# Reciprocal squared norms spread by one-pass products of a rounded part and its rest, first images on other queues, and parts reordered

## What was changed

The reciprocal norm is squared as before. ScalarE then copies it times a 0/1 column (stat_low) into a float32r tile, so that the upper 16 rows of each group of 32 hold the rounded value and the others zero; VectorE subtracts this from the squared value, so that, once written as float32r, the lower 16 rows hold the value rounded and the upper 16 its rest. The sums of the amplitudes are made in both rows, and the selector adds both. GpSimd copies the selector once into a float32r tile. The first half of image 0 is loaded by the SyncE queue ahead of the weights, and the first half of image 1 by GpSimd's queue. On TensorE nine filler products stand at the start instead of six, amplify 0 comes before center 0 4, and two steps of the second mixture of experts move to before turn_all 0; on VectorE the folding of the batch-norm constants comes first.

```diff
     "PE": """
-        unread 6, center 0 0, center 0 1, root 0 0, center 0 2, center 0 3, spread 0 0, root 0 1, center 0 4, amplify 0, center 0 5, spread 0 1, spread 0 2,
+        unread 9, center 0 0, center 0 1, root 0 0, center 0 2, center 0 3, spread 0 0, root 0 1, amplify 0, center 0 4, center 0 5, spread 0 1, spread 0 2,
...
-        spread 4 0, spread 4 1, warm 2 1, spread 4 2, mix 1, logits 0 0, logits 0 1, mix 1, logits 0 2, mix 5, turn_all 0, mix 1, spread 3 3, spread 3 4, mix 1,
+        spread 4 0, spread 4 1, warm 2 1, spread 4 2, mix 1, logits 0 0, logits 0 1, mix 1, logits 0 2, mix 7, turn_all 0, spread 3 3, spread 3 4,
...
     "ACT": """
-        constants, moments 0 0, root 0 0, moments 0 1, moments 0 2, moments 0 3, root 0 1, moments 0 4, amplify 0, moments 0 5, root 0 2, amplify 1, amplify 2,
+        constants, moments 0 0, root 0 0, moments 0 1, moments 0 2, moments 0 3, root 0 1, amplify 0, moments 0 4, moments 0 5, root 0 2, amplify 1, amplify 2,
...
     "DVE": """
-        root 0 0, constants, spread 0 0, root 0 1, spread 0 1, spread 0 2, l1 0, root 0 2, shifted 0, shifted 1, shifted 2, shifted 3, spread 0 3, spread 0 4,
-        l1 1, shifted 4, shifted 5, spread 0 5, shifted 6, shifted 7, shifted 8, shifted 9, spread_l1 0, l1 2, shifted 10, shifted 11, shifted 12, shifted 13,
+        constants, root 0 0, spread 0 0, root 0 1, spread 0 1, spread 0 2, l1 0, root 0 2, shifted 0, shifted 1, shifted 2, shifted 3, spread 0 3, spread 0 4,
+        l1 1, shifted 4, shifted 5, spread 0 5, shifted 6, shifted 7, l1_split 0, shifted 8, shifted 9, l1_split 1, spread_l1 0, l1 2, shifted 10, shifted 11, shifted 12, shifted 13,
...
-        shifted 25, fc 0, fc 1, l1 4, shifted 26, shifted 27, shifted 28, shifted 29, shifted 30, shifted 31, shifted 32, spread_l1 2, spread_l1 3, shifted 33,
-        shifted 34, shifted 35, shifted 36, shifted 37, fc 2, shifted 38, shifted 39, shifted 40, l1 5, shifted 41, shifted 42, shifted 43, shifted 44,
-        shifted 45, shifted 46, shifted 47, root 1 0, fc 3, spread_l1 4, spread 1 0, spread_l1 5, spread 1 1, spread 1 2, fc 4, fc 5, center_w2, root 1 1, root 1 2,
+        shifted 25, fc 0, l1_split 2, fc 1, l1_split 3, l1 4, shifted 26, shifted 27, shifted 28, shifted 29, shifted 30, shifted 31, shifted 32, spread_l1 2, spread_l1 3, shifted 33,
+        shifted 34, shifted 35, shifted 36, shifted 37, fc 2, shifted 38, shifted 39, shifted 40, l1 5, shifted 41, shifted 42, shifted 43, shifted 44, l1_split 4,
+        shifted 45, shifted 46, l1_split 5, shifted 47, root 1 0, fc 3, spread_l1 4, spread 1 0, spread_l1 5, spread 1 1, spread 1 2, fc 4, fc 5, center_w2, root 1 1, root 1 2,
...
+        rl1high = sb("rl1high", [32 * PIECES, PIECE], F32R)
+        rl1rows = sb("rl1rows", [32 * PIECES, 2, PIECE], F32R)
+        half_sel = sb("half_sel", [32 * PIECES, PIECES, 128], F32R)
...
-        filled, still, first_x = sem("filled"), sem("still"), sem("first_x")
+        filled, still, second_x = sem("filled"), sem("still"), sem("second_x")
...
+        l1_high, l1_rows, half_done = sem("l1_high"), sem("l1_rows"), sem("half_done")
...
         @block.sync
...
+            sp.dma_start(X[0:64, 0:PIX], xv[0, 0]).then_inc(x_in[0], 16)
...
-            for p in range(1, PAIRS):
+            sp.dma_start(early[:, at_e["stat_rows"][0]:at_e["l1_sum"][0]], early_in[:, at_e["stat_rows"][0]:at_e["l1_sum"][0]]).then_inc(rows_ld, 16)
+            for p in range(2, PAIRS):
...
-                if p == 1:
-                    sp.dma_start(early[:, at_e["stat_rows"][0]:at_e["l1_sum"][0]], early_in[:, at_e["stat_rows"][0]:at_e["l1_sum"][0]]).then_inc(rows_ld, 16)
...
-                        pe.wait_ge(x_in[p], 32 if p else 16)
-                    pe.wait_ge(first_x, 16)
+                        pe.wait_ge(x_in[p], 16 if p == 1 else 32)
+                    if images_for(c) > 1:
+                        pe.wait_ge(second_x, 16)
...
             def spread_l1(c):
...
-                pe.wait_ge(l1_sq, c + 1)
+                pe.wait_ge(l1_rows, c + 1)
...
+                    pe.wait_ge(half_done, 1)
...
-                sel = E("half_rows").rearrange("p (k m) -> p k m", k=PIECES)
                 for k in range(PIECES):
-                    mm = pe.matmul(PS[:, FC_BANK[c % 2], k * PIECE:(k + 1) * PIECE], sel[:, k], rl1sq[:, c % 2, :], start=True, stop=True,
+                    mm = pe.matmul(PS[:, FC_BANK[c % 2], k * PIECE:(k + 1) * PIECE], half_sel[:, k], rl1rows[:, c % 2, :], start=True, stop=True,
...
             def l1(c):
...
+                act.wait_ge(l1_sq, c + 1)
+                if c > 0:
+                    act.wait_ge(l1_rows, c)
+                act.activation(rl1high[:, :], rl1sq[:, c % 2, :], ACT.Copy, scale=E("stat_low")).then_inc(l1_high, 1)
...
         @block.gpsimd
...
-            pool.dma_start(X[0:64, 0:PIX], xv[0, 0]).then_inc(first_x, 16)
+            pool.dma_start(X[0:64, PIX:2 * PIX], xv[1, 0]).then_inc(second_x, 16)
...
+            pool.wait_ge(sel_done, GCH)
+            pool.wait_ge(early_ld, 16)
+            pool.tensor_copy(half_sel[:, :, :], E("half_rows").rearrange("p (k m) -> p k m", k=PIECES)).then_inc(half_done, 1)
...
+            def l1_split(c):
+                ve.wait_ge(l1_high, c + 1)
+                if c > 1:
+                    ve.wait_ge(l1_bc, c - 1)
+                ve.tensor_tensor(rl1rows[:, c % 2, :], rl1sq[:, c % 2, :], rl1high[:, :].bitcast(F32), ALU.subtract).then_inc(l1_rows, 1)
...
-                    "l1": l1, "shifted": shifted, "spread_l1": spread_l1, "fc": fc,
+                    "l1": l1, "l1_split": l1_split, "shifted": shifted, "spread_l1": spread_l1, "fc": fc,
...
     for k in range(PIECES):
-        l1_sum[:, k, k] = MID / 128
+        l1_sum[:, k, k] = l1_sum[:, k, 16 + k] = MID / 128
         for half in range(2):
-            half_rows[k, half, k, half, :] = 1
+            half_rows[k, half, k, half, :] = half_rows[k, 16 + half, k, half, :] = 1
```

## The program it belongs to

```python
x = jnp.einsum('bchw,oc->bohw', x0, w11)          # 64 -> 32 channels
x = jax.nn.relu(_bn(x, g1, b1, m1, v1))
l1 = jnp.sum(jnp.abs(x), axis=1, keepdims=True)
x = x / jnp.maximum(l1, L1_EPS)
gram = x[:, iu0] * x[:, iu1]                      # all pairs of 32 channels
y = jnp.einsum('bphw,op->bohw', gram, w12)
y = jax.nn.relu(_bn(y, g2, b2, m2, v2))
cat = jnp.concatenate((y, x0), axis=1)
return jnp.einsum('bchw,oc->bohw', cat, wfc) + bfc[None, :, None, None]
```

## Where the time went without the edit

| | before |
|---|---|
| median of 3 runs | 288.39 us (288.17 to 289.09) |
| the profiled execution's own time | 287.14 us |
| its span | 285.3 us |
| TensorE busy (MATMUL) | 269.7 us, 95% |
| VectorE busy | 156.7 us, 55% |
| ScalarE busy | 142.0 us, 50% |
| GpSimd busy | 33.3 us, 12% |
| granted TensorE clock, mean | 0.999 |

### Its profile

One profiled execution on the slowest core, in us unless ns is written; L12 is line 12 of the kernel. 1 busy time (PEld: TensorE's weight loads), 2 busy tenths in 40 slices (PEclk: granted clock), 3 DMA queues, 4 the chain that ended last, 5 costly groups with the idle time before them and its releaser, 6 DMA issues.

```text
span 285.3 us, 6450 instructions
## 1 busy us (share of the span) xinstructions
PE 269.7 (95%) x2474; PEld 139.5 (49%) x2474; DVE 156.7 (55%) x357; ACT 142.0 (50%) x225; POOL 33.3 (12%) x74
## 2 busy tenths in 40 slices
PE   5899999999889898999899999999999999999993
PEld 4464444346665446757355434533344444444672
DVE  3676887787753385556635148473344444444444
ACT  3642242524358665046612355265555566666672
POOL 6224546400025200000000000000000000000000
PEclk9999999999999999999999999999999999999999
DMA  7716768770000000000008980000966900800010
GB/s 189 287 48 180 217 201 227 205 267 0 0 2 1 2 1 2 2 0 2 0 20 203 209 173 1 2 0 14 191 142 142 192 0 2 177 10 2 0 39 22
DMA packets 11566, 24.09 MB, mean 84 GB/s; under 512 B 2192, under 2 KB 4400, under 8 KB 11408
## 3 DMA queue, kind: packets, MB, share of 16 engines
q1 hardware_dynamic: 9808, 19.19, 27.2%
q0 software_dynamic: 1328, 3.84, 5.4%
q10 hardware_dynamic: 400, 0.66, 0.8%
HBM read 14.73 MB, written 1.33 MB: 56 GB/s over the span
## 4 chain that ended last, share of the span: by engine, by line
PE 82%; DVE 9%; ACT 3%; issue 3%; DMA 2%; DVEq 1%; ACTq 0%; POOLq 0%
PE PS L803 21%; PE PS L780 21%; PE PS L735 6%; PE PS L610 6%; PE PS L506 4%; PE PS L562 3%; PE PS L540 3%; PE PS L708 2%; PE PS L690 2%; PE PS L627 2%; PE PS L599 2%; PE PS L575 2%; DMA X<-x_in 2%; PE PS L634 2%; PE PS L749 2%
## 5 line engine op out<-in xcount | busy, mean ns | idle before, releaser
L780 PE MATMUL PS<-N,late 64*64 64x512 f32 (+1 forms) x640 | 70.8, 550 | 0.0
L942 ACT ACTIVATE amp<-PS,late 128x1024 f32<-128x1024 f32 (+1 forms) x40 | 39.0, 1025 | 32.2 <-PE PS L780 32.2
L942 ACT ACTIVATE h<-PS,late 128x1024 f32<-128x1024 f32 (+1 forms) x40 | 39.2, 1025 | 31.8 <-PE PS L780 31.8
L780 PEld LDWEIGHTS PS<-N,late 64*64 64x64 f32 x640 | 26.1, 133 | 32.5 <-issue 31.5
L803 PE MATMUL PS<-amp,late 64*64 64x512 f32 (+1 forms) x320 | 35.3, 549 | 0.0
L803 PE MATMUL PS<-h,late 64*64 64x512 f32 (+1 forms) x320 | 35.0, 548 | 0.0
L1297 DVE SCALAR_TENSOR_TENSOR D<-PS,late,moved 128x512 f32<-128x512 f32 (+1 forms) x24 | 14.8, 657 | 28.5 <-PE PS L803 23.0
L1297 DVE SCALAR_TENSOR_TENSOR D<-PS,late,gB_odd 128x512 f32<-128x512 f32 x16 | 11.3, 747 | 28.9 <-PE PS L803 28.9
L1303 DVE TENSOR_TENSOR X<-D,X 128x512 f32<-128x512 f32 (+1 forms) x40 | 25.3, 633 | 2.1
L407 POOL DMA_DIRECT2D moved<-amp x40 | 19.7, 497 | 26.7 <-DMA moved<-amp 13.3
L844 ACT ACTIVATE Q<-PS 128x384 f32<-128x384 f32 x24 | 11.6, 488 | 21.4 <-PE PS L506 21.3
(11 more groups left out here) (151 smaller groups left out, 290.2 us busy)
## 6 DMA issues: line engine op xcount, KB each, us to landing
gB_odd<-gates_hbm SPq DMA_DIRECT2D x4, 1024.0 KB, 13.6
moved<-amp SPq DMA_DIRECT2D x40, 96.0 KB, 3.2
moved<-amp POOLq DMA_DIRECT2D x35, 96.0 KB, 2.9
moved<-gates_hbm SPq DMA_DIRECT2D x4, 512.0 KB, 7.3
moved<-gates_hbm SPq DMA_DIRECT2D x2, 1024.0 KB, 9.7
late<-late_in SPq DMA_DIRECT2D x1, 1852.0 KB, 7.5
moved<-gates_hbm SPq DMA_DIRECT2D x4, 256.0 KB, 5.4
mix<-mix_in SPq DMA_DIRECT2D x1, 897.0 KB, 9.3
```

What stands on the lines that cost most here:

```text
L780: mm = pe.matmul(PS[64 * r:64 * r + 64, 2 * ring(n) + half, 0:w], L("w1")[rows, u:u + 64], N[rows, a:a + w], start=True, stop=True, skip_g ...
L942: act.activation(h2[n // 2 % 2][:, 2 * (n % 2):2 * (n % 2) + 2, 0:w], pair(ring(n), w), ACT.Gelu, bias=L("b1")[:, BLOCKS * g + b:BLOCKS * ...
```

## On the chip

Change in run time: -0.38%.

The changed kernel takes 287.64 us as the median of 22 runs, where the kernel before takes 288.60 us; the ratio is 0.9962 with a 95% interval of 0.9948 to 0.9975. That is 1.1 us less (288.6 x 0.0038), between 0.7 and 1.5 us, where 2.3 us less had been forecast.

What follows compares the result with a forecast made beforehand. TensorE was taken to bound the kernel where the change acts. From 288.4 us, 3.3 us off for the spreads, 1.3 us back for the longer path and 0.3 us off at the start gave 286.1 us, range 284.5 to 288.1 us.

Steps and rivals of the forecast that it cites:

- The price of the new products: Spread of the reciprocal norm on TensorE: four 96-column products take at most 0.42 us per chunk, against 0.96 us before.
- The step that failed: Spreads of the reciprocal norm: 0.54 us less TensorE time in each of six chunks, 3.3 us in all.
- VectorE's products stand on the chain around 60.95 us: VectorE has idle time, but its queue is in order and its products are themselves on the chain there.
- The path: Extra ScalarE pass and VectorE subtraction per chunk, about 0.28 and 0.29 us; 1.3 us taken back, first pair gaining least.
- The rival that every spread would stall by 0.8 us, to 290 us: Split value comes late at the spreads; TensorE, then VectorE stall some 0.8 us per chunk, about 290 us; slower: chance 0.09.
- The start: First centring's wait for its image: half leaves on a queue issuing 0.5 us earlier, but nine fillers; 0.3 us gained.
- The moved expert steps: Moving the expert blocks only reorders a full TensorE; counted as nothing.

## Looking back

### Why the prediction missed by half

The forecast had the right direction and the wrong size: 2.3 us less, where 1.1 us less was measured.

- **The price of the new products was nearly right.** They were reckoned at 0.42 us per chunk instead of 0.96 us. With the copy and the subtraction taken out, so that in this stage nothing but the products changed, TensorE passed the first two spreads in 1.02 us instead of 1.96 us: 0.51 us per chunk instead of 0.98 us, so 0.47 us saved where 0.54 us had been booked.
- **The step that failed: 0.54 us of TensorE in each of six chunks, 3.3 us in all, were booked as time of the kernel.** With copy and subtraction taken out altogether, the stage (on TensorE, from the first spread of the norm to the first centring behind the block's last product, fc 5) became only 1.25 us shorter (38.16 us against 39.41 us with the two-pass spread). This is the main cause of the small gain: TensorE is busy nearly all the time there, 38.25 of the 39.41 us, but VectorE is close behind it, 11.4 of the 13 us between 29 and 42 us in the kernel with the two-pass spread. The six spreads stand in three pairs, and 1.08 us had been booked for each. TensorE got past the first pair 0.94 us sooner, but of this 0.39 us came back before the second pair, where it waited 0.45 us for a product that VectorE had still to make. The second pair took only 0.42 us less, as its second spread waited 0.41 us for the PSUM bank that VectorE had to empty of the second chunk's last product (fc 1). The third pair took 0.43 us less, with VectorE's rows for the next layer norm between its spreads, and 0.15 us came back behind it: 0.94 - 0.39 + 0.42 + 0.43 - 0.15 = 1.25 us. VectorE's own work stayed as long (31.5 and 31.3 us); its waits for the spread (0.7 us) went, and its wait for the sums of the amplitudes behind the second pair fell from 1.8 to 1.3 us. A chain of waits that runs over TensorE shows who came last, not by how little. The forecast saw that VectorE's products stand on the chain around 60.95 us, and used that only to price the path.
- **The path was priced too high.** 1.3 us were taken back for the copy, the subtraction and their waits, the path that splits the value into rounded part and rest. With the whole path kept and two-pass products, the stage took 0.54 us longer; with one-pass products the path costs 0.46 us. Of this, 0.16 us is waiting for the split rows, shown by a kernel that did the same work without waiting for it (38.46 us against 38.62 us). The two errors partly cancelled: 3.3 - 1.3 = 2.0 us were forecast for the spread, 1.25 - 0.46 = 0.8 us arrived (39.40 us to 38.62 us). The new spread alone, on the kernel before, was measured at 0.9976 of its time (0.9953 to 1.0000), 0.7 us less, with the stage at 38.63 us.
- **The rival that every spread would stall by 0.8 us, to 290 us, didn't come.** In the trace of the changed kernel TensorE's waits for the split rows come to 0.8 us over all six chunks, as the group of its line shows (count | busy us, mean ns | idle before, releaser):

```profile
L632 PE MATMUL PS<-rl1rows,half_sel 128*128 128x96 f32 x24 | 3.9, 283 | 0.9 <-DVE rl1rows L1125 0.8
```

- **The start was reckoned at 0.3 us and gave 0.17 us up to the first spread of the norm in the two profiled executions, but these two don't tell what it is worth.** The first centring began 0.66 us earlier, the first sums of squares behind it only 0.06 us. In the changed kernel the four products of the first two centrings follow each other without a wait, but last 2.56 us together, where the kernel before needed 1.54 us; their records have a mean of 796 ns against 508 ns. How long these products take changes from execution to execution: with the new spread alone, on the loads and the order of the kernel before, they took 3.27 us, and the first spread of the norm began at 30.20 us instead of 28.96 us. With the new loads it began between 28.48 and 28.91 us in six traces. What made the products long is not shown. The traces hold a record of the granted clock only from 4.6 us on in the kernel before, from 7.4 us in the changed one and from 9.1 us in the run with 3.27 us, so a lower clock up to then is likely, and argued only. Where the products were short, image 1 was the limit: with the expert steps put back the second centring waited 1.21 us for it (the first line is from the new spread alone, the others from this run).

```profile
5.69 3.27 PE L510 MATMUL PS<-X,early 128*128 128x384 f32 x4 [1.59 <-DMA X<-x_in]
```

```profile
4.97 0.81 PE L511 MATMUL PS<-X,early 128*128 128x384 f32 x2
...
6.99 0.88 PE L511 MATMUL PS<-X,early 128*128 128x384 f32 x2 [1.21 <-DMA X<-x_in]
```

- **The moved expert steps were counted as nothing.** Behind the stage the kernel takes 216.7 us in the three traces with the move in which the granted clock stayed at 1.00, and 216.9 to 217.0 us in the three without it, so the move gives some 0.25 us there. In the two other traces with it the clock fell, and this part took 218.3 and 218.4 us. With the steps put back the median was 286.66 us against 287.64 us, with overlapping intervals. What the move is worth over many executions stays open.

The order in VectorE's queue decides when a short operation is done. The Trainium skill, TensorE: Matmul & The Clock Gate, under "Architectural detail: the array is 16× 32×32, not 1× 128×128", says that the queues of ScalarE and VectorE are strictly first in, first out. The trace agrees: in the changed kernel the second subtraction starts at 29.46 us, behind two products that VectorE had ahead of it, though the copy that it needs was done by 28.18 us (27.81 + 0.37) and VectorE stood idle until 28.36 us. From the timeline of the changed kernel:

```profile
27.81 0.37 ACT L883 ACTIVATE rl1high<-rl1sq,early 128x96 fp32r<-128x96 f32 x1 [0.32 <-DVE rl1rows L1125]
...
28.36 1.18 DVE L1141 TENSOR_TENSOR h<-moved,amp 128x384 f32<-128x384 f32 x2 [0.65 <-PE PS L615]
...
29.46 0.25 DVE L1125 TENSOR_TENSOR rl1rows<-rl1sq,rl1high 128x96 fp32r<-128x96 f32 x1
```

### What to carry to other kernels

Before an engine's saved time is booked, look at the second engine in the same stretch: what it has idle there, and what that idle time waits for. Where both are near 90% busy and hand buffers to each other, the second engine's waits for the operation that gets shorter, and for what stands right behind it, are a better first estimate than the time of the operation. In the kernel before VectorE waited 0.8 us for the spreads and 1.8 us for the sums behind one pair; 3.3 us were booked and 1.25 us came. And add to that engine as little as possible that has to run in its order: here the added path took 0.46 us of the 1.25 us back. A stretch of one stage between two fixed instructions of one engine told apart 0.16 us here (38.62, 38.63 and 38.62 us in three kernels with the same stage), where the ratios of the total times of the same kernels to the kernel before had intervals 0.7 us wide and more.

### What the runs showed of the hardware

A float32r product with 96 columns and 128 rows wasn't dearer here than one with 128 columns and 96 rows: both have a median MATMUL record of some 0.275 us, and in the changed kernel the weight loads of four of the one span 0.52 us, those of three of the other 0.41 us. The copy that scales by a column took 0.37 us for 128x96 where the square of the same size took 0.28 us, also where the square wrote float32r itself.

Unforeseen was the lower granted clock behind the gates of the first mixture of experts. In the kernel with one-pass products of the rounded part alone, without copy and subtraction, TensorE has two gaps there, of 0.86 us and 0.41 us (each ended by a VectorE operation), and then the busy times by stretch show (PE, PEld, DVE, ACT, POOL, granted clock, DMA share, GB/s):

```profile
144.00:146.00 2.00, 1.59 (x14) 0.83 (x17) 1.61 (x4) 0.00 (x0) 0.00 (x0) 0.83 0.19 37
146.00:148.00 2.00, 2.00 (x20) 0.92 (x16) 0.00 (x0) 0.00 (x0) 0.00 (x0) 0.50 0.34 78
```

The same stretches of the changed kernel, with the same two gaps:

```profile
144.00:146.00 2.00, 1.42 (x13) 1.27 (x17) 1.11 (x5) 0.00 (x0) 0.00 (x0) 1.00 0.17 32
146.00:148.00 2.00, 2.00 (x28) 0.99 (x32) 0.56 (x1) 0.00 (x0) 0.00 (x0) 1.00 0.03 7
```

0.50 is the lower level, 1.2 GHz instead of 2.4 GHz. It came in this execution and in that of the kernel that makes the split but doesn't wait for it, and not in the other six traces. From the first centring behind the last product of the convolution block to the end these two took 218.4 us (285.0 - 66.64) and 218.3 us; the changed kernel and the two others with the same gaps and no fall took 216.7 us. So such a fall costs 1.7 us, more than the whole change brings. The Trainium skill, TensorE: Matmul & The Clock Gate, under "What's actually happening", says that the throttled state is the default and that activity releases it. The trace agrees in so far as the fall follows the two gaps; that the same gaps stayed without a fall in three other traces shows that the gaps alone don't decide it, and why some kernels meet it more often is not settled here. It is the likely reason, argued and not shown, why the kernel with the new loads and the new order but the old spread took 289.08 us, though its profiled execution (286.53 us) was faster than any run of the kernel before that it was timed with: its six runs at a mean granted clock of 0.994 or less took 288.7 us and more, the median of its five others was 287.5 us. It isn't the whole spread of times, as the changed kernel took 287.9 us and more in ten of 22 runs at a mean clock of 1.000; what parts those is not known here.
